# Graph layer with gathered adjacency rows: another order of the gathered rows over the partitions

### What is the reference?

```python
# x (5000,128), adj (5000,5000) of 0/1, h0 (5000,128), y (5000,16) one-hot, weight (256,128), bias (128)
h = jnp.maximum(_layernorm(x), 0.0)
masked = adj * (y @ y.T)                       # neighbours with the same label
masked = masked / jnp.maximum(jnp.sum(jnp.abs(masked), axis=1, keepdims=True), 1e-12)
x = x + 0.9 * (masked @ h) + 0.1 * h0
h = jnp.maximum(_layernorm(x), 0.0)
x = x + jnp.maximum(jnp.concatenate([h, adj @ h], axis=1) @ weight + bias, 0.0)
```

### Which lines change?

The constants and buffers change so that raw row i of a tile no longer lands in partition i. The partitions are numbered (h, x, r) with h = 2, x = 16, r = 4, and the list's 128 entries (r, x, h) are dealt out to them: the 16 label rows land in partitions 35, 39, ..., 63 and 99, 103, ..., 127. `spread_ident` is the identity with its columns in that order; a matmul with it moves the finished list to the new partitions. A node slot now begins with 128 columns of `spread_ident`, the gathered node row follows, and a ScalarE copy puts the tile's 16 labels into the 16 columns of the label rows before `turn_moving`, which is now an ordinary matmul. The list is copied from PSUM to SBUF one tile earlier or two checks earlier, so that TensorE can move it. The checks of raw entries read 128 partitions in place of 112. Lists of GpSimd's constants grow from 18 to 21.

```diff
-    Y_AT, X_AT, H_AT, A_AT = G, G + C, G + C + F, G + C + 2 * F
+    Y_AT, X_AT, H_AT, A_AT = P, P + C, P + C + F, P + C + 2 * F
...
+        def spread_out(columns):
+            return columns.rearrange("p (r x h) -> p h x r", r=4, h=2)
...
+                def spread_part(k):                      # TensorE
+                    at = 2 * sum(m for _, _, m in PARTS[:k])
+                    cols = slice(at, at + 2 * PARTS[k][2])
+                    pe.wait_ge(list_copied, k + 1)
+                    nc.tensor.matmul(spread_ps[:, cols], spread_ident[:, :], list_sb[:, cols],
+                                     start=True, stop=True).then_inc(list_spread, 1)
...
+                    if t + AHEAD == PARTS[0][1] + 8:
+                        spread_part(0)
...
                 def turn_moving(g):
-                    pe.wait_ge(node_in[g % NODE_SLOTS], 16 * (g // NODE_SLOTS + 1))
-                    pe.wait_ge(slots_marked, NODE_SLOTS)
+                    pe.wait_ge(labels_spread, g + 1)
                     wait_bank(pe, "moving", g)
-                    nc.tensor.transpose(bank_of("moving", g)[:, 0:G], node[0:G, g % NODE_SLOTS, 0:P],
-                                        ident[0:G, 0:G]).then_inc(moving_turned, 1)
+                    nc.tensor.matmul(bank_of("moving", g)[:, 0:G], node[0:G, g % NODE_SLOTS, 0:P],
+                                     ident[0:G, 0:G], start=True, stop=True).then_inc(moving_turned, 1)
...
+                    if g == 1 and q == 6:
+                        spread_part(1)
...
+                def spread_labels(g):                    # ScalarE
+                    act.wait_ge(slots_marked, min(g + 1, NODE_SLOTS))
+                    act.wait_ge(node_in[g % NODE_SLOTS], 16 * (g // NODE_SLOTS + 1))
+                    row = node[0:G, g % NODE_SLOTS, :]
+                    nc.scalar.activation(row[:, 0:P].rearrange("p (h x e r) -> p h x e r", h=2, x=2, r=4)[:, :, 1, :, 3],
+                                         row[:, Y_AT:Y_AT + C].rearrange("p (e h) -> p h e", h=2), ACT.Copy).then_inc(labels_spread, 1)
...
+                spread_labels(0)
                 copy_moving(0)
                 for g in range(LISTED):
                     for q in range(GROUPS):
+                        if q == MOVE - LAG and g + 1 < LISTED:
+                            spread_labels(g + 1)
                         if q == MOVE and g + 1 < LISTED:
                             copy_moving(g + 1)
...
                 def finish_list(k):                      # VectorE: same arithmetic, on list_sb for index and filled,
+                    v.wait_ge(list_spread, k + 1)        # on spread_ps for half_index, now on 128 partitions
...
+                def copy_list(k):
+                    v.wait_ge(gathered_list, k + 1)
+                    nc.vector.tensor_copy(list_sb[0:G, at:at + 2 * n], list_ps[0:G, at:at + 2 * n]).then_inc(list_copied, 1)
...
-                    entries = raw[0:G, g % SLOTS, i * PART:(i + 1) * PART]
+                    entries = raw[:, g % SLOTS, i * PART:(i + 1) * PART]
...
+                known(nc.gpsimd.tensor_copy(spread_ident[:, :].rearrange("p (h x r) -> p h x r", h=2, r=4), spread_out(ident[:, :])))
...
-                for h in range(HALVES):
-                    numbers(half_index[:, h, :], [[0, LISTED]], HALVES * (N + 1 - G) + h, HALVES)
+                part = 0
+                for _, _, n in PARTS:
+                    known(nc.gpsimd.memset(list_sb[:, part:part + n], 0.0))
+                    numbers(list_sb[:, part + n:part + 2 * n], [[0, n]], 1 - G, 1)
+                    part += 2 * n
...
-                    nc.gpsimd.tensor_copy(node[0:G, s, 0:G], ident[0:G, 0:G]).then_inc(slots_marked, 1)
+                    nc.gpsimd.tensor_copy(node[0:G, s, 0:P], spread_ident[0:G, :]).then_inc(slots_marked, 1)
...
-                    nc.gpsimd.indirect_dma_start(node[0:G, g % NODE_SLOTS, G:NODE], None, node_rows,
+                    nc.gpsimd.indirect_dma_start(node[0:G, g % NODE_SLOTS, Y_AT:NODE], None, node_rows,
```

More of the change, by code:

```diff
@@ L129, in listed_path @@
         filled = sb("filled", [P, LISTED])
+        list_sb = sb("list_sb", [P, 2 * LISTED])
         index = sb("index", [P, LISTED], U32)
@@ L133, in listed_path @@
         ones = sb("ones", [P, P])
+        spread_ident = sb("spread_ident", [P, P])
         before = sb("before", [P, P], BF16)
@@ L180, in listed_path @@
         list_ps = bank(6)[:, REST:REST + 2 * LISTED]
+        spread_ps = bank(6)[:, REST + 2 * LISTED:REST + 4 * LISTED]
         product_ps = turn_ps + [sum_ps[LISTED % 2]]
@@ L184, in listed_path @@
         constants = sem("constants")
-        CONSTANTS = 18
+        CONSTANTS = 21
+        labels_spread = sem("labels_spread")
         labels_cleared = sem("labels_cleared")
@@ L215, in listed_path @@
         gathered_list = sem("gathered_list")
+        list_copied = sem("list_copied")
+        list_spread = sem("list_spread")
         list_ready = sem("list_ready")
@@ L725, in finish_list @@
                     at = sum(m for _, _, m in PARTS[:k])
-                    v.wait_ge(gathered_list, k + 1)
[L727 to L730, removed]
@@ L731, in finish_list @@
-                    nc.vector.tensor_scalar(filled[0:G, at:at + n], listed[0:G, at:at + n], float(N), None, ALU.is_lt)
-                    for h in range(HALVES):
-                        nc.vector.tensor_scalar(half_index[0:G, h, at:at + n], listed[0:G, at:at + n], float(HALVES), float(h),
-                                                ALU.mult, ALU.add)
-                    nc.vector.tensor_copy(index[0:G, at:at + n], listed[0:G, at:at + n]).then_inc(list_ready, 1)
+                    last = nc.vector.tensor_scalar(listed[0:G, at:at + n], list_sb[0:G, 2 * at:2 * at + n], float(ROWS), float(N),
+                                                   ALU.mult, ALU.add)
@@ new lines, in finish_list @@
+                    link(last)
+                    link(nc.vector.tensor_tensor(listed[0:G, at:at + n], listed[0:G, at:at + n],
+                                                 list_sb[0:G, 2 * at + n:2 * at + 2 * n], ALU.add))
+                    nc.vector.tensor_scalar(filled[0:G, at:at + n], listed[0:G, at:at + n], float(N), None, ALU.is_lt)
+                    link(nc.vector.tensor_copy(index[0:G, at:at + n], listed[0:G, at:at + n]))
+                    v.wait_ge(list_spread, k + 1)
+                    link(nc.vector.tensor_scalar(listed[:, at:at + n], spread_ps[:, 2 * at:2 * at + n], float(ROWS), float(N),
+                                                 ALU.mult, ALU.add))
@@ new lines, in finish_list @@
+                    link(nc.vector.tensor_tensor(listed[:, at:at + n], listed[:, at:at + n],
+                                                 spread_ps[:, 2 * at + n:2 * at + 2 * n], ALU.add))
+                    for h in range(HALVES):
+                        last = nc.vector.tensor_scalar(half_index[:, h, at:at + n], listed[:, at:at + n], float(HALVES), float(h),
+                                                       ALU.mult, ALU.add)
+                    last.then_inc(list_ready, 1)
+                def copy_list(k):
+                    n = PARTS[k][2]
+                    at = 2 * sum(m for _, _, m in PARTS[:k])
+                    v.wait_ge(gathered_list, k + 1)
+                    nc.vector.tensor_copy(list_sb[0:G, at:at + 2 * n], list_ps[0:G, at:at + 2 * n]).then_inc(list_copied, 1)
+                    v.wait_ge(list_copied, k + 1)
@@ L749, in _ @@
                     if t == PARTS[0][1] + 7:
+                        copy_list(0)
+                    if t == PARTS[0][1] + 8:
                         finish_list(0)
@@ L762, in check @@
                         v.wait_ge(own_counted, CHUNKS)
-                    entries = raw[0:G, g % SLOTS, i * PART:(i + 1) * PART]
-                    nc.vector.scalar_tensor_tensor(out=junk[0:G, k % 2 * PART:(k % 2 + 1) * PART], in0=entries, scalar=1.0, in1=entries,
-                                                   op0=ALU.is_equal, op1=ALU.is_equal, accum_out=fit[0:G, k:k + 1],
+                    entries = raw[:, g % SLOTS, i * PART:(i + 1) * PART]
+                    nc.vector.scalar_tensor_tensor(out=junk[:, k % 2 * PART:(k % 2 + 1) * PART], in0=entries, scalar=1.0, in1=entries,
+                                                   op0=ALU.is_equal, op1=ALU.is_equal, accum_out=fit[:, k:k + 1],
                                                    saturate=False).then_inc(checked, 1)
@@ L825, in check_listed @@
                     v.wait_ge(checked, LISTED * PIECES)
-                    link(nc.vector.reduce_sum(bad[0:G, 5:6], fit[0:G, :], AX.X))
-                    link(nc.vector.tensor_scalar(bad[0:G, 5:6], bad[0:G, 5:6], -1.0, float(LISTED * N), ALU.mult, ALU.add))
+                    link(nc.vector.reduce_sum(bad[:, 5:6], fit[:, :], AX.X))
+                    link(nc.vector.tensor_scalar(bad[:, 5:6], bad[:, 5:6], -1.0, float(LISTED * N), ALU.mult, ALU.add))
```

(2 more changed lines are left out.)

### What does the profiler show before the change?

The page is one execution under the profiler, slowest core; times in us unless marked ns, Lnnn a source line. Parts: engine busy times, 40 slices in busy tenths (PEclk is TensorE's granted clock), DMA queues, the critical chain, the costliest instruction groups (busy, mean ns, idle before and its releaser), DMA issues.

```text
span 254.5 us, 5669 instructions; the slowest of 8 cores (248.8 to 254.5 us)
## 1 busy us (share of the span) xinstructions
PE 196.4 (77%) x2076; PEld 157.3 (62%) x2076; DVE 196.9 (77%) x521; ACT 160.7 (63%) x311; POOL 141.8 (56%) x153
## 2 busy tenths in 40 slices
PE   1974493778988777999777789779699877999830
PEld 0321272656987666788566668658478766887530
DVE  3179989797763999979985988887769897467991
ACT  2251956656932796498676689668579867887200
POOL 7000739389892195578664878777568787310100
PEclk9995577599979999999999999999799999999855
DMA  7999999968999984339999999999899996300010
GB/s 181 328 317 321 304 322 317 342 197 288 237 309 314 315 300 113 108 128 290 300 286 312 289 297 303 315 278 279 287 265 278 321 292 209 116 5 0 0 53 6
DMA packets 8769, 60.59 MB, mean 238 GB/s; under 512 B 1848, under 2 KB 2105, under 8 KB 4020
## 3 DMA queue, kind: packets, MB, share of 16 engines
q0 software_dynamic: 6256, 43.02, 54.6%
q1 hardware_dynamic: 2482, 17.18, 21.1%
HBM read 67.20 MB, written 0.33 MB: 265 GB/s over the span
## 4 chain that ended last, share of the span: by engine, by line
PE 37%; DVE 21%; POOL 17%; DMA 11%; issue 10%; ACT 1%; POOLq 0%; DVEq 0%; ACTq 0%
PE psum L453 12%; DMA x_all<-node_rows,index 11%; PE psum L363 9%; POOL raw L976 6%; PE psum L437 5%; DVE masked_own L689 5%; POOL x_all L985 5%; DVE junk L764 4%; PE psum L352 4%; PE psum L403 3%; POOL x L996 3%; PE psum L461 2%; DVE stats L666 2%; DVE row_hot L718 2%; POOL raw L914 1%
## 5 line engine op out<-in xcount | busy, mean ns | idle before, releaser
L573 ACT ACTIVATE masked<-psum,minus_one 125x448 fp8e4<-125x448 f32 x170 | 98.5, 635 | 15.3 <-PE psum L437 14.7
L453 PE MATMUL psum<-first,masked 125*128 125x257 f16 x680 | 105.2, 277 | 3.7 <-ACT masked L573 3.7
L764 DVE SCALAR_TENSOR_TENSOR junk<-raw 112x1250 fp8e4<-112x1250 f32 x68 | 102.0, 1517 | 3.5 <-ACT junk L550 3.5
L453 PEld LDWEIGHTS psum<-first,masked 125*128 125x128 fp8e4 x680 | 59.3, 99 | 9.5 <-ACT masked L573 4.1
L437 PE MATMUL psum<-moving,raw 128*128 128x112 bf16 (+1 forms) x680 | 61.8, 214 | 1.9 <-ACT ring L623 1.5
L437 PEld LDWEIGHTS psum<-moving,raw 128*128 128x128 bf16 (+1 forms) x680 | 51.7, 102 | 8.7 <-ACT ring L623 2.1
L976 POOL DMA_INDIRECT raw<-adj_rows,half_index x34 | 43.7, 1287 | 19.7 <-issue 14.9
L363 PE MATMUL psum<-first,masked_own 125*128 125x128 f16 (+1 forms) x400 | 32.7, 243 | 3.0 <-POOL first L949 3.0
L985 POOL DMA_INDIRECT x_all<-node_rows,index x17 | 26.9, 1584 | 12.2 <-PE psum L437 10.2
L363 PEld LDWEIGHTS psum<-first,masked_own 125*128 125x128 fp8e4 x400 | 28.8, 111 | 7.2 <-issue 4.9
L352 PE MATMUL psum<-raw 96*128 96x512 bf16 (+1 forms) x80 | 21.4, 360 | 13.8 <-DVE masked_own L689 13.7
(11 more groups left out here) (131 smaller groups left out, 220.1 us busy)
## 6 DMA issues: line engine op xcount, KB each, us to landing
ring<-at_own SPq DMA_DIRECT2D x5, 1562.5 KB, 24.4
raw<-at_own SPq DMA_DIRECT2D x2, 1562.5 KB, 36.8
x_all<-x_nodes SPq DMA_DIRECT2D x4, 640.0 KB, 25.5
at_keep<-at_own SPq DMA_DIRECT2D x1, 1562.5 KB, 9.5
raw<-y_t SPq DMA_DIRECT2D x1, 625.0 KB, 5.5
raw<-adj_rows,half_index POOLq DMA_INDIRECT x34, 10.7
x<-h_own SPq DMA_DIRECT2D x1, 320.0 KB, 38.8
ring<-y_nodes SPq DMA_DIRECT2D x1, 320.0 KB, 11.7
```

The source lines that it names most:

```text
L453: last = nc.tensor.matmul(sum_ps[g % 2][:, 0:SUM], masked[0:ROWS, n % MASKED, b * G:b * G + P], first[0:ROWS, j, :], start=j == 0, stop=j ...
L573: nc.scalar.activation(masked[0:ROWS, n % MASKED, 0:GROUP], bank_of("group", n)[0:ROWS, 0:GROUP], ACT.Relu, bias=minus_one[0:ROWS], satura ...
L764: nc.vector.scalar_tensor_tensor(out=junk[0:G, k % 2 * PART:(k % 2 + 1) * PART], in0=entries, scalar=1.0, in1=entries, op0=ALU.is_equal, o ...
```

### How long did it take before?

| | before |
|---|---|
| median of 3 runs | 256.9 us |
| profiled execution: own time | 256.25 us |
| its span, slowest core | 254.5 us (cores: 248.8 to 254.5) |
| busy PE / DVE / ACT / POOL | 196.4 / 196.9 / 160.7 / 141.8 us |
| bytes by DMA | 60.59 MB in 8769 packets |
| chain of waits: PE / DVE / POOL / DMA / issue | 37 / 21 / 17 / 11 / 10% of the span |
| mean granted clock, slowest core | 0.904 |

### What was expected?

The prediction took the kernel to wait on gathers from about 115 to 218 us, paced by the slowest DMA engine. From 256.9 us, 8 won and 2 added gave about 251; predicted 251.0 us, range 245 to 258.

### Did it help?

The edit cost 1.2% of the run time.

The kernel after takes 259.9 us (median of 12 runs, 258.46 to 263.41) against 257.0 us of the kernel before on the same chip: ratio 1.0117, 95% interval 1.0074 to 1.016. The forecast was 251.0 us, in 245 to 258: it is slower where faster was expected, though by less than 2%. The ratios in this text compare only executions in which no die ran slower at a lower granted clock than the other, so they can differ a little from the quotient of the medians.

The account below looks back on a forecast made before the run.

Parts of the forecast that it names:

- 8 us won and 2 lost: Whole kernel: 0.65 us a tile won over 12 tiles; 1 us lost to constants and list chain, 1 us to label copy.
- The gather stage is bound by DMA: About 115 to 218 us: kernel waits on gathers, 8.64 us a tile; 7.36 with nothing left to load, 1.28 to win.
- A heavy engine carries 10.6% less: Gathers from the fourth tile: full engine's load falls from 189 to 169 KB a tile, 0.9 us, taken as 0.65.
- the sign of it: Gather stage: DMA engines already over 90% busy on average, which light engines should not allow; counted against the full 0.9 us.
- The forecast's other ground for the discount: DMA queue: its 6256 packets are as many as if skipped label rows still were packets.
- The early stage ran at 304 to 342 GB/s: Early stage, evenly spread: its rate was taken to allow the gather stage's gain of 0.65 us a tile.
- The constants and the longer list chain cost 1 us: Added work: a GpSimd copy ahead of all else and a longer list chain, 1 us together.
- ScalarE's label copy costs 1 us in all: Each tile's chain: ScalarE's copy of labels is mostly hidden in the wait, 1 us in all.
- The strongest way to the other side: Gather stage: shared DMA rate, nothing won; ScalarE's wait adds 0.3 us to 14 tiles, 262 us; slower had chance 0.08.
- One reading: Gather stage, profile before: all 40ths of the span but the last show DMA engines at 9 tenths.

### Why was the prediction wrong?

The kernel became slower, 259.9 us for 257.0 (ratio 1.0117), because the change put a longer list chain on VectorE's path in the own stage, which costs most of the 3.9 us lost there, while the even load won only 2.2 us of the gather stage. With the list merely finished one tile earlier and the rest of the change kept, the kernel takes 255.4 us, ratio 0.997 (0.993 to 1.001). The forecast had 8 us won and 2 lost; in the mean of the cores 2.2 were won and 4.4 lost.

- **The gather stage is bound by DMA, and TensorE could go down to 7.4 us a tile, which leaves 1.28 us to win.** Not borne out. The 7.4 (7.29 after) was read at the end, where GpSimd has no gathers left to issue. With the odd cores' lists emptied, those cores moved 2 GB/s and still took 8.5 us a tile, GpSimd busy for 73.5 of 80 us and TensorE waiting for it; the gathering cores of that run took 8.4. Before, a tile took 9.0 us (98.8 / 11), after 8.75 (96.2 / 11). So what was run leaves 0.5 to 0.6 us a tile to win and not 1.28, and GpSimd, which the forecast did not look at, stood next. The change also gave it more to do, 7.3 us a tile for 6.6; why its operations became longer is not shown.
- **A heavy engine carries 10.6% less, worth 0.65 us a tile, 8 us in all.** This is the step that failed most: the eleven tiles went from 98.8 to 96.2 us, 0.24 us a tile, and 2.2 us in all. The map of the loads is borne out: with label rows arranged to keep two engines free of raw rows, exactly 14 packets were in flight for more than half of the time. That is the map of the Trainium skill, "DMA: Bandwidth & Descriptors", section "The descriptor swizzle", by which an engine writes 4 partitions and the 4 that lie 32 further; this chip agrees. But the capacity of the light engines had been lost only in small part. Before, packets of 10,000 bytes took 406 ns while 12 were in flight and 510 ns with 16, and the rate was 285 and 299 GB/s; over the whole stage it rose from 287 to 296. The forecast had seen the sign of it, engines over 90% busy where four should have idled, and discounted the sum only from 0.9 to 0.65. How busy they were is explained in part only: were packets equally long on all engines, four engines with 8 raw packets a tile for 16 would leave about 14.3 in flight (an estimate from 492 ns a packet and 1.7 us of node rows), and 14.9 are counted; the records do not name the engine. The forecast's other ground for the discount, packets of the skipped rows, is nothing: they are there, but of 4 bytes and about 10 ns. It gave a heavy engine 8 node rows, but these were evenly dealt out already: packets of 7,176 and 3,588 bytes stand three to one in every kernel, as with 7 rows an engine. That changes its 10.6% little.
- **The early stage ran at 304 to 342 GB/s, so the gathers can.** The rate of the gathers rose from 287 to 296 GB/s, not more. With four of the eight cores gathering nothing, the other four reached 302 to 317. So a part of the limit is shared by the cores (0.4 us a tile); what is left, 8.4 us a tile, is what a core without gathered data takes too (8.5).
- **The constants and the longer list chain cost 1 us.** Mis-sized: 3.9 us by the last own mask, 4.4 by the first gathered tile. The constants were sized well (TensorE starts at 6.10 us, before 5.68). The list was not. It moved from a place behind which VectorE still waited 0.8 us for TensorE to the far side of the next mask, where it stood for 3.66 us with everything behind it. Two of its operations, 5 columns wide, took 1.04 and 1.20 us, not 0.17, and ended at 51.38 and 52.62 us, with GpSimd's operations that began at 50.23 and 51.32 and ended at 51.36 and 52.59. The Trainium skill, "SBUF — State Buffer", section "SBUF: two separate sides", says that a VectorE operation in a two-port mode, or with two inputs in SBUF while GpSimd's reads SBUF, and GpSimd lock each other out for a whole instruction. The trace agrees for the first of the two, an addition with both inputs in SBUF: the same addition with one input in PSUM took 0.16 us under GpSimd's next operation (52.92, inside 52.67 to 53.79). The second has one input, in SBUF; whether it ran in a two-port mode no trace shows. With the list one tile earlier both take 0.17 us and 3.0 of the 3.9 us return.
- **ScalarE's label copy costs 1 us in all.** It costs less: with the label rows left in place and all of the added work kept, tile 1 to tile 17 takes 143.6 us, before 143.3. ScalarE now stands in the wait for the node rows (23.6 us) three groups earlier, but the masks it holds back are made good within the tile.
- **The strongest way to the other side**, a rate shared by all engines and nothing won, named half of what happened: the engines share most of the rate, and little was won. It priced ScalarE's held masks at 0.3 us a tile, which did not come, and not the list chain, which did. Its sum is off by one: 256.9 with 14 times 0.3 and 2 is 263, not 262. One reading was off as well, with no effect: a second slice of the stage, at 178 us, shows DMA engines at 8 tenths.

How much the even load is worth in time, and not in the trace, is only roughly known: the three kernels with the same added work and an uneven load measured 1.036, 1.012 and 1.021 of before, the kernel after 1.0117, with intervals of about 1% to either side of the three. The traces give 0.9 to 2.6 us over eleven tiles, and the 0.9 is not clear of noise.

### What carries over to other kernels?

Before crediting a balance of DMA engines with the share of its load, look whether the engines that should idle do so in the trace, and whether the rate falls with them; here two idle engines of sixteen cost hardly any rate (288 GB/s for 287), and the other packets got shorter. Before taking the time of a tile at the end as the floor, look which engine has stopped working there; here GpSimd had no gathers left to issue, and with them a tile took 8.5 us and not 7.4, even with no data to gather. Before moving small operations on an in-order engine, look what that engine would do in their place: six operations were free inside a wait for TensorE, with 0.8 us of it to spare, and a longer chain one mask later cost 3 us. Keep one operand of a small VectorE operation in PSUM, or keep it clear of GpSimd's long ones, if it stands on the path (0.16 us for 1.04 here).

### What did the runs show that was not expected?

- Gathering into 112 partitions in place of 128, the 16 others not even read, took 281.4 us in place of 256.4. The load looked even (16 packets or more in flight nearly always), but packets of 10,000 bytes took 655 ns against 492, and the rate was 230 to 261 GB/s against 280 to 297.
- The rows skipped by the bounds check are still packets, but of 4 bytes and some 10 ns each; they cost the DMA engines next to nothing. GpSimd's issues do not get cheaper by them: with all rows skipped, its two gathers of raw rows took 1.60 us each and the one of node rows 2.08, in the kernel after 1.59 and 1.33.
- With half of the cores silent, 69% of the 10,000 byte packets took at most 385 ns, against 55% in the kernel after; the longest still took about 2,000 ns. So not all of the long packets come from other cores' gathers.
